# Splitting two VectorE operations of the first edge pass of a graph network kernel

**Trace summary.** The page is one execution under the profiler, slowest core; times in us unless marked ns, Lnnn a source line. Parts: engine busy times, 40 slices in busy tenths (PEclk is TensorE's granted clock), DMA queues, the critical chain, the costliest instruction groups (busy, mean ns, idle before and its releaser), DMA issues.

```text
span 2417.7 us, 59935 instructions
## 1 busy us (share of the span) xinstructions
PE 1989.3 (82%) x19505; PEld 1744.8 (72%) x19505; DVE 1495.0 (62%) x3414; ACT 959.5 (40%) x1452; POOL 1543.2 (64%) x1470
## 2 busy tenths in 40 slices
PE   4677777777777778888774999689999979999993
PEld 2466666666666666766664999579998868999993
DVE  8688888888888887988863777612222251222227
ACT  1277887887887887555540111210000031000000
POOL 0077777777777777777772001377777667777752
PEclk8799999999999999887867999899999977999996
DMA  8334444444444453322225777436666623666641
GB/s 265 119 119 155 154 158 158 152 156 159 153 154 160 155 161 117 88 82 80 80 68 196 272 264 276 166 113 220 220 217 216 213 86 118 223 215 224 213 156 55
DMA packets 184614, 396.13 MB, mean 164 GB/s; under 512 B 75367, under 2 KB 105669, under 8 KB 178239
## 3 DMA queue, kind: packets, MB, share of 16 engines
q1 hardware_dynamic: 139455, 300.74, 37.6%
q0 software_dynamic: 45056, 94.07, 12.0%
HBM read 257.42 MB, written 137.20 MB: 163 GB/s over the span
## 4 chain that ended last, share of the span: by engine, by line
PE 52%; POOL 13%; ACT 12%; issue 11%; DVE 9%; DMA 2%; ACTq 0%; DVEq 0%; POOLq 0%; SPq 0%
PE ps L1846 21%; POOL m_dram L732 10%; PE ps L1926 7%; PE ps L1830 5%; PE ps L1693 4%; PE ps L1785 3%; ACT middle L879 3%; ACT middle L881 3%; ACT root L901 3%; PE ps L1671 2%; PE ps L1723 2%; POOL ring L768 2%; PE ps L1699 2%; PE ps L1967 1%; PE ps L1766 1%
## 5 line engine op out<-in xcount | busy, mean ns | idle before, releaser
L732 POOL DMA_INDIRECT m_dram<-early,add_idx x416 | 471.8, 1134 | 239.7 <-issue 238.8
L1846 PE MATMUL ps<-middle,early 128*128 128x256 bf16 x4998 | 571.9, 274 | 0.0
L1846 PEld LDWEIGHTS ps<-middle,early 128*128 128x128 bf16 x4998 | 493.2, 101 | 55.5
L732 POOL DMA_INDIRECT m_dram<-middle,add_idx x416 | 446.8, 1074 | 126.8 <-issue 125.3
L1414 DVE TENSOR_TENSOR aggT<-ps,aggT 128x32 f32 x576 | 110.6, 192 | 477.9 <-PE ps L1830 418.7
L768 POOL DMA_INDIRECT ring<-h_dram,idx_stage x288 | 272.3, 946 | 90.1 <-issue 84.9
L768 POOL DMA_INDIRECT ring<-x_dram,idx_stage x288 | 272.2, 945 | 87.6 <-issue 83.7
L1693 PE MATMUL ps<-early,wf 21*128 21x128 f32 x1664 | 257.6, 297 | 77.4 <-issue 28.7
L1693 PEld LDWEIGHTS ps<-early,wf 21*128 21x128 f32 x1664 | 217.6, 200 | 132.0 <-issue 128.3
L1723 PE MATMUL ps<-wf,middle 128*128 128x128 f32 x1664 | 269.0, 313 | 0.0
L1699 PE MATMUL ps<-ring,early 32*128 32x128 f32 x1664 | 260.2, 299 | 0.0
(11 more groups left out here) (237 smaller groups left out, 3695.7 us busy)
## 6 DMA issues: line engine op xcount, KB each, us to landing
middle<-a_dram SPq DMA_DIRECT2D x102, 768.0 KB
a_dram<-root SPq DMA_DIRECT2D x119, 448.0 KB, 2.5
root<-m_dram SPq DMA_DIRECT2D x33, 1254.0 KB, 5.8
middle<-a_dram SPq DMA_DIRECT2D x34, 832.0 KB
aggT<-m_dram SPq DMA_DIRECT2D x16, 1254.0 KB, 6.0
ring<-h_dram SPq DMA_DIRECT2D x832, 16.0 KB
early<-in_edge_weight SPq DMA_DIRECT2D x103, 128.0 KB
m_dram<-aggT SPq DMA_DIRECT2D x7, 1848.0 KB, 19.1
```

What stands on the lines that cost most here:

```text
L732: nc.gpsimd.indirect_dma_start(out=m_dram[:, :], out_offset=bass.IndirectOffsetOnAxis(ap=add_idx[:, v, j:j + 1], axis=0), in_=msg[v // 4][ ...
L1846: ins = nc.tensor.matmul(ps[:, 1 - u // 4, 0:SPAN], xs[:, k, w, :], a_ring[:, w, :], start=w == 0 and k == 0, stop=w == NW - 1 and k == 2)
```

**Timings so far.**

- median of 3 runs: 2410.11 us (2406.87 to 2411.78)
- profiled execution, its own time: 2419.5 us
- span of the profiled execution: 2417.7 us
- PE, PE weight load: 1989.3 us, 1744.8 us busy
- VectorE (DVE): 1495.0 us busy
- ScalarE (ACT): 959.5 us busy
- GpSimd (POOL): 1543.2 us busy

**Computes.**

```python
h = x @ W_in + b_in
Wij = ssp(f_ij @ Wf1 + bf1) @ Wf2 + bf2
Wij = Wij * rcut_ij[:, None]
x_ij = h[idx_j] * Wij
agg = jax.ops.segment_sum(x_ij, idx_i, num_segments=n_atoms)
...
out = ssp(agg @ Wo1 + bo1) @ Wo2 + bo2
```

**Patch.** The target one-hots of a chunk are made in two operations, columns 0 to 127 and 128 to 255 of each of the seven windows, into the same tile. The spread of a pair is made in two operations of one step's 512 columns each; the rank product of the first step now stands between them. The semaphores are raised by the last operation as before.

```diff
@@ -1316,8 +1316,9 @@
                     dve.wait_ge(s["t_sb"], g + 1)
                 if c >= 2 or later(g, 1):
                     dve.wait_ge(s["a_ps"], 2 * (n if c == 0 else n - 2 if c == 1 else n - 1))
-                for k, hots, width in ((0, lo_slots, P), (1, dst_slots, SPAN)):
-                    ins = pair_rows(hots[:, (c + 1) % 2], slot_table[:, k, c * GW:(c + 1) * GW, :], from_one, GW, width)
+                pair_rows(lo_slots[:, (c + 1) % 2], slot_table[:, 0, c * GW:(c + 1) * GW, :], from_one, GW, P)
+                for half in (slice(0, P), slice(P, SPAN)):
+                    ins = pair_rows(dst_slots[:, (c + 1) % 2, :, half], slot_table[:, 1, c * GW:(c + 1) * GW, :], from_one[:, half], GW, P)
                 ins.then_inc(s["sd_ready"], 1)
 
             def batch_histogram(n, k):
@@ -1328,6 +1329,11 @@
                 ins = nc.vector.tensor_tensor(hi_hot8[:, k], dst_hi[:, bass.ds(8 * n, 8)].unsqueeze(2).broadcast_to([P, 8, NW]),
                                               iota_row[:, 0:NW].unsqueeze(1).broadcast_to([P, 8, NW]), ALU.is_equal)
                 ins.then_inc(s["hist_ready"], 1)
+
+            def spread_rows(v):
+
+                return nc.vector.scalar_tensor_tensor(near_spread(v), rel_row[AT_NEAR, v % 4, :], near_col[AT_NEAR, :], weight_row[AT_NEAR, v % 4, :],
+                                                      ALU.is_equal, ALU.mult)
 
             def ordered0(i, u, ph):
                 c = back(i, u, 3)
@@ -1349,12 +1355,12 @@
                     dve.wait_ge(s[f"edge_rows_loaded{v // 2 % 2}"], 32 * (2 * k + v // 4 + 1))
                     if later(q, 4):
                         dve.wait_ge(s["rows_psum"], q - 2)
-                    nc.vector.scalar_tensor_tensor(spread_pairs[v // 2 % 2][AT_NEAR, :], rel_row[AT_NEAR, v % 4:v % 4 + 2, :].rearrange("p a e -> p (a e)"),
-                                                   near_col[AT_NEAR, :], weight_row[AT_NEAR, v % 4:v % 4 + 2, :].rearrange("p a e -> p (a e)"),
-                                                   ALU.is_equal, ALU.mult).then_inc(s["spread_ready"], 1)
+                    spread_rows(v)
                 if c:
                     k, v, q = c
                     rank_edges(v, q)
+                if c and u % 2:
+                    spread_rows(v + 1).then_inc(s["spread_ready"], 1)
                 nq = i * U + u + 1
                 if u % 2 and (not isinstance(nq, int) or nq < Q):
                     if later(nq, 4):
```

**Effect.** Slower: a run takes 0.97% more time than it did.

The kernel became slower: 2435.47 us (median of 4 runs, 2430.24 to 2440.79) against 2408.49 us before (4 runs, 2406.47 to 2411.78). The ratio is 1.0097, with a 95% interval of 1.0075 to 1.0119.

The account below looks back on a forecast made before the run. The prediction took the producers to set the pace while adjacency is built and GpSimd in the last nine groups. From 2410 us, -9 - 4 + 8 = -5 us; it predicted 2404 us, range 2386 to 2419.

Parts of the forecast that it names:

- Long VectorE operations hold GpSimd off, shorter ones let it in sooner: First pass: scatters wait for long VectorE operations to end; costs 0.62 us for the spread, 0.36 us for two halves.
- Worth 9 us in the last groups: Last nine groups of eight steps, where GpSimd sets the pace: 36 pairs gain 0.26 us each, 9 us.
- There the producers set the pace, and faster scatters can win some 4 us once: While adjacency is built, GpSimd is only 4.5 us behind VectorE's message buffers; faster scatters win at most that lag.
- Of 16 us added about half passes into the step, 8 us: VectorE's added time in the building stage, from one-hot halves and split spread; half passes, since VectorE idles elsewhere.
- The earlier rank product I count as nothing: First step's rank product, moved between the two spread operations on VectorE: no cost or gain.
- The strongest way to the other side: 2426 us, with no scatter let in: Building stage: all 16 us of added VectorE time lies on the producers' loop, halves admit no scatter; slower, chance 0.18.

**Why the prediction was wrong.**

The prediction was 2404 us (its terms, added to the 2410 us that it started from, give 2405); measured were 27 us slower than before. It was put together from a gain in the last groups, a small one in the building stage, and a cost in VectorE's time of which half was to hide.

**The main cause.** The target one-hots in halves make the loss, and most of it is TensorE's clock falling to half at steps of the building stage in which VectorE then waits for TensorE. With the halves alone the kernel took 2433.98 us against 2412.72 us before, a ratio of 1.0095, as the full change has 1.0097; with the spread in two alone it took 2410.66 us, a ratio of 0.9995.

The building stage repeats a group of eight steps, so groups of one kernel can be compared. Busy time by stretch, kernel with the halves alone: two groups, then the fourth and the fifth step of the first of them, then of the second. The columns are the stretch and its length in us, busy time of TensorE, its weight load, VectorE, ScalarE and GpSimd, the granted clock, DMA share and GB/s:

```profile
474.66:520.02 45.36, 34.02 (x401) 28.62 (x401) 39.81 (x88) 36.82 (x56) 33.35 (x33) 0.96 0.48 153
377.45:425.09 47.64, 38.22 (x401) 32.45 (x401) 40.20 (x89) 36.70 (x56) 33.55 (x33) 0.86 0.45 146
491.66:496.77 5.11, 3.16 (x41) 2.90 (x42) 5.05 (x10) 4.11 (x7) 3.61 (x5) 1.00 0.60 186
496.77:502.76 5.99, 4.76 (x55) 3.82 (x52) 5.05 (x14) 5.34 (x9) 4.77 (x5) 1.00 0.43 151
394.91:400.46 5.55, 4.76 (x36) 4.35 (x37) 5.09 (x11) 3.37 (x6) 3.12 (x3) 0.57 0.51 152
400.46:407.82 7.36, 6.15 (x61) 4.71 (x59) 5.12 (x14) 5.81 (x10) 5.53 (x7) 0.86 0.38 130
```

The instructions are the same; with the clock at 0.57 in the fourth step the two steps took 12.91 us where they took 11.10. The added time is VectorE's wait for TensorE's adjacency product, ahead of the source one-hots of the fifth step, in the undisturbed group and then in the other:

```profile
499.18 0.64 DVE L1152 TENSOR_TENSOR aggT<-aggT,from_one 128x896 bf16<-128x896 bf16 x1 [0.87 <-PE ps L1786]
```

```profile
404.26 0.62 DVE L1152 TENSOR_TENSOR aggT<-aggT,from_one 128x896 bf16<-128x896 bf16 x1 [2.12 <-PE ps L1786]
```

All twelve whole groups of this kernel sort that way. Five had the fourth step at full clock and took 45.3 to 45.4 us; seven had it at 0.54 to 0.69 and took 47.3 to 49.6 us. In each of the seven a step with half clock stands before the first step that is longer, so the clock comes first. Before, nine groups took 44.9 to 45.0 us and three, with the half clock in the second and the fourth step, 45.7 to 46.1 us. Busy time of two groups of the kernel before:

```profile
375.56:420.49 44.93, 32.41 (x401) 27.52 (x401) 39.00 (x81) 36.74 (x56) 35.17 (x33) 1.00 0.48 156
555.33:601.47 46.14, 36.93 (x401) 31.26 (x401) 39.13 (x82) 36.75 (x56) 36.07 (x34) 0.89 0.48 154
```

Over twelve groups the halves cost 21.4 us (563.7 against 542.3). About 5 us of it is what an undisturbed group lost, 0.4 us each: there the halves' own time (0.07 us per chunk, seven chunks) and delayed conversions of the slot numbers (0.33 or 0.42 us instead of 0.17) are in it. The other 16 us came in the disturbed groups. VectorE's idle time went from 0.68 to 0.78 us per step, and all of that lies ahead of the source one-hots (0.47 to 0.57 us). GpSimd, which had waited 0.6 us for message products between 200 and 860 us, waited 39 us. With the one-hots cut by windows instead of columns the kernel lost 0.5%, the undisturbed groups took 45.4 us again and the others up to 47.5 us.

**"Long VectorE operations hold GpSimd off, shorter ones let it in sooner."** Right. With the spread in two the last 288 scatters took 1.05 us on average instead of 1.12. The Trainium skill's page "SBUF — State Buffer" (section "Who interferes with whom") states that a VectorE instruction with two SBUF inputs contends with a GpSimd instruction that reads SBUF, and that "Issue order, not op shape, decides who blocks". The trace agrees with both: scatters took 1.50 to 1.70 us behind one-hots and spreads, which have two inputs in SBUF, and with the halves the conversion, which has one, was held to 0.42 us behind a scatter. The page also has, in its section "SBUF: two separate sides", the one that starts first keep the port for its whole instruction; here a spread that started 0.06 us into a scatter (549.74 against 549.68) took its usual 1.27 us and the scatter 0.96 us, so by the profile's spans the hold is shorter than that. The prediction used only one direction, VectorE holding off GpSimd. The other exists too, but it is a small part of the loss.

**"Worth 9 us in the last groups."** The gain came, and the size was too low. From the start of the 545th scatter, the first of the last nine groups, to the start of the last it took 407.7 us before (882.54 to 1290.26) and 387.0 us after (926.10 to 1313.05), 21 us less. The spread in two alone gave 19 us of it (389.2 us). Shorter operations are not the whole reason: with nothing cut and a rank product computed twice it took 400.3 us, 7 us less than before.

**"There the producers set the pace, and faster scatters can win some 4 us once."** The producers did set the pace, and they slowed down, so GpSimd ran out of work and no gain came.

**"Of 16 us added about half passes into the step, 8 us."** This term failed most, and not by the share. VectorE's list grew by 0.28 us per step (5.25 against 4.97), 38 us over 136 steps, not 16. The share that hid was near the forecast where the clock did not bear on the group: with the halves alone VectorE was occupied about 0.8 us longer in an undisturbed group and the group was 0.4 us longer; with the rank product twice it was 0.95 and 0.59 us, with the spread in two alone 1.22 and 0.72 us. With the full change no group of the twelve was undisturbed; the shortest length of each of the eight steps adds up to 46.2 us, 1.3 us over before, so some 22 us over 17 groups (an estimate) where the prediction had 8. The longer list comes from the spread in two, which occupied 0.22 us more per pair where 0.1 us was forecast, from the halves (0.07 us per chunk, as forecast after overlap), from the delayed conversions and from the term below.

**"The earlier rank product I count as nothing."** It costs. With the product between the two spreads, spread and product occupied 1.13 us per step, back to back 1.03 us, before 0.96 us; and the kernel with the two back to back and whole target one-hots took 2396.48 us, 0.9931 of before, where the product between left it at 0.9995.

**TensorE's clock has no term in the sum.** It was put at nothing without a reason, and it was the largest cost. The groups took 48.2 us on average after the change and 45.2 us before, 3.0 us more; 1.3 us of that is the longer list, the other 1.7 us, some 30 us over 17 groups (an estimate), is clock. The granted clock of the building stage fell from 0.94 to 0.86. It falls to half (1.2 GHz) after TensorE stood idle, as at 515.0 us after the change, behind an idle time of 1.11 us that ended at 514.71. GpSimd's lag behind VectorE took up a part of these 52 us: its 545th scatter came 44 us later. With 21 us given back the last scatter ends 22.8 us later (1314.0 against 1291.2).

**"The strongest way to the other side: 2426 us, with no scatter let in."** The time was nearer; the reason was not the one that acted. Scatters were let in, as their mean in the building stage fell from 1.10 to 1.05 us, and the loss came from the longer list and the clock.

**What stays open.** Why the half clock falls more often, and at costlier steps, once the one-hots are in halves was not traced; with the spread in two alone the mean clock of the stage was nearly the same (0.90 against 0.89), but only two of its twelve groups took over 47 us, where seven did with the halves. The delayed conversion was not taken away by itself. No run held VectorE's added time inside the group fixed while the clock changed other than as it fell by itself. A small fill behind the whole one-hots changed nothing (ratio 1.0003), but it did not lengthen VectorE's list either (4.97 us per step), so it says nothing on added time.

**What to carry to other kernels.**

Before shortening an operation that holds another engine off, ask in each stage which of the two sets the pace: here the relief was worth 21 us where GpSimd did and nothing where it did not. Where the work repeats in groups, compare the same step of several groups, with the granted clock beside each, before reading anything from a mean: here a mean clock of 0.90 went with no loss in one kernel and 1% in another, as it matters in which step the clock falls. Idle time hid some two fifths of the added VectorE work here, not all of it. And cut an operation without putting another between the parts unless that one is urgent, as each change costs time in the list.

**What the runs showed of the hardware.**

TensorE's matmuls of 128 columns with 32 rows (line 1700, kernel with the halves alone) took 283 ns on average in a step at full clock (491.66 to 496.77) and 436 ns in the same step of another group at 0.57 (394.91 to 400.46). A group of the kernel before took 44.9 us at a mean clock of 1.00 (375.56 to 420.49) and also at 0.92 (284.73 to 329.67), where the half clock lay in its first and sixth step, but 46.1 us at 0.89 (555.33 to 601.47), where it lay in the second, fourth and seventh.

A conversion of 128 x 16 numbers on VectorE took 0.17 us in the gap between two scatters of GpSimd and 0.33 or 0.42 us when it began 0.60 or 0.51 us after a scatter's start: it ended 0.93 us after that start in both cases, just before the scatter's span of 0.96 us was over. The other way round it depends on who comes first. A scatter that starts inside a one-hot or a spread ends only some 0.8 to 0.9 us after that operation does (539.90 + 1.70 = 541.60, the spread's end being 540.77), while one that was there first was not delayed and did not delay a spread. Timeline of the kernel before:

```profile
549.68 0.96 POOL L732 DMA_INDIRECT m_dram<-middle,add_idx  x1 [0.30 <-issue]
549.74 1.27 DVE L1352 SCALAR_TENSOR_TENSOR early<-early,near_col 32x1024 f32<-32x1024 bf16 x1
```

The spread starts 0.06 us into the scatter, and both take what they take undisturbed. The pattern repeats closely: the third step of a group took 5.95 or 5.96 us in ten of thirteen groups of the kernel before. So the two engines fall into fixed places against each other, and a small operation can shift them: with a rank product computed twice the late scatters were shorter by 0.03 us (1.115 to 1.090 us).
